# Splitting the rows of a batch 8/8 in turn, against 11/5 by halves of the sequence, with one program branching on the core's parity

**Profile.** The page is one execution under the profiler, slowest core; times in us unless marked ns, Lnnn a source line. Parts: engine busy times, 40 slices in busy tenths (PEclk is TensorE's granted clock), DMA queues, the critical chain, the costliest instruction groups (busy, mean ns, idle before and its releaser), DMA issues.

```text
span 292.3 us, 7370 instructions; the slowest of 8 cores (291.2 to 292.3 us)
## 1 busy us (share of the span) xinstructions
PE 278.6 (95%) x1941; PEld 263.1 (90%) x1941; DVE 227.6 (78%) x619; ACT 121.9 (42%) x282; POOL 169.9 (58%) x334
## 2 busy tenths in 40 slices
PE   8899999899999999999999999999999999999993
PEld 7799769899999999998998999999999887699872
DVE  0887668899896787897796886788987787886665
ACT  2457865733325315405215204204141486665341
POOL 2468987789878768845845844545212108670074
PEclk9999999999999999999999999999999999999998
DMA  6998012000000000000000000000000000010101
GB/s 123 327 252 314 8 65 82 0 3 2 2 1 2 1 2 1 2 0 1 3 0 2 2 0 3 2 1 1 2 0 3 1 0 2 1 38 1 38 18 56
DMA packets 4456, 9.98 MB, mean 34 GB/s; under 512 B 704, under 2 KB 1856, under 8 KB 4288
## 3 DMA queue, kind: packets, MB, share of 16 engines
q1 hardware_dynamic: 4416, 9.52, 10.5%
HBM read 8.47 MB, written 1.05 MB: 33 GB/s over the span
## 4 chain that ended last, share of the span: by engine, by line
PE 77%; DVE 10%; issue 7%; POOL 3%; ACT 1%; DVEq 1%; POOLq 0%; ACTq 0%
PE b_X L108 32%; PE b_F L108 15%; PE c_S L108 5%; PE a_qp L108 4%; PE a_kvp L615 3%; DVE x L1865 2%; PE c_T L1898 2%; PE c_Y L108 2%; PE a_qp L657 2%; PE b_X L1513 2%; DVE c_cmax L1827 2%; PE b_X L1515 1%; PE b_X L1514 1%; POOL x L1772 1%; PE a_misc L650 1%
## 5 line engine op out<-in xcount | busy, mean ns | idle before, releaser
L108 PE MATMUL b_X<-w_lo,b_h2T_hi 128*128 128x384 f32 x224 | 71.3, 318 | 0.0
L108 PE MATMUL b_X<-w_hi,b_h2T_hi 128*128 128x384 f32 x224 | 69.2, 309 | 0.0
L108 PE MATMUL b_X<-w_hi,b_h2T_lo 128*128 128x384 f32 x224 | 68.9, 308 | 0.0
L1399 DVE SCALAR_TENSOR_TENSOR b_acc<-b_X,b_mask,b_acc 128x384 f32<-128x384 f32 x112 | 59.2, 547 | 10.4 <-PE b_X L108 8.0
L108 PEld LDWEIGHTS b_X<-w_lo,b_h2T_hi 128*128 128x128 f32 x224 | 42.1, 188 | 1.2 <-issue 0.8
L108 PEld LDWEIGHTS b_X<-w_hi,b_h2T_hi 128*128 128x128 f32 x224 | 42.2, 188 | 0.2
L108 PEld LDWEIGHTS b_X<-w_hi,b_h2T_lo 128*128 128x128 f32 x224 | 42.1, 188 | 0.0
L1772 POOL TENSOR_TENSOR x<-x,c_term 128x256 f32<-128x256 f32 x24 | 17.7, 739 | 21.9 <-ACT c_term L1812 19.1
L1193 ACT ACTIVATE b_expo<-b_gated 128x16 f32<-128x16 f32 x8 | 1.7, 217 | 45.9 <-DVE b_gated L1378 45.9
L1036 POOL TENSOR_TENSOR b_rstd<-b_ve,minus_half 128x2 f32<-128x2 f32 x24 | 17.7, 736 | 3.6
L1034 POOL TENSOR_SCALAR b_ve<-b_mv 128x2 f32<-128x2 f32 x24 | 5.4, 225 | 21.1 <-DVE b_mv L1283 20.0
(11 more groups left out here) (295 smaller groups left out, 874.2 us busy)
## 6 DMA issues: line engine op xcount, KB each, us to landing
raw_early<-Wkvq SPq DMA_DIRECT2D x4, 384.0 KB, 15.7
w_raw<-Wkvq SPq DMA_DIRECT2D x4, 384.0 KB, 17.0
x<-x_in SPq DMA_DIRECT2D x4, 256.0 KB, 6.1
x<-x_in SPq DMA_DIRECT2D x2, 512.0 KB, 7.6
wo_raw<-Wo SPq DMA_DIRECT2D x1, 1024.0 KB, 5.9
out<-x SPq DMA_DIRECT2D x3, 256.0 KB, 2.5
wo_raw<-W SPq DMA_DIRECT2D x1, 512.0 KB, 9.4
a_w_raw<-W SPq DMA_DIRECT2D x1, 512.0 KB, 12.4
```

What stands on the lines that cost most here:

```text
L108: last = eng.matmul(out, a, b, start=(begin and i == 0), stop=(end and i == n - 1))
L1399: dve.scalar_tensor_tensor(out=acc[:, b % 2, i, 0:w], in0=expert_bank(k)[:, 0:w], scalar=mask[:, b % 2, i, e:e + 1], in1=acc[:, b % 2, i, ...
```

**Old kernel.**

| what | us |
|---|---|
| median of 3 runs | 294.19 (293.98 to 294.66) |
| span of the profiled execution, slowest core | 292.3 |
| spans of the 8 cores | 291.2 to 292.3 |
| PE (TensorE) busy, 1941 matmuls | 278.6 (95%) |
| DVE (VectorE) busy | 227.6 (78%) |
| ACT (ScalarE) busy | 121.9 (42%) |
| POOL (GpSimd) busy | 169.9 (58%) |
| share of the chain that ended last: PE / DVE / issue | 77% / 10% / 7% |

**Reference program.**

```python
# x: 4 batches x 2048 tokens x 256 channels; 16 tiles of 128 tokens per batch
x = x + _L0_attn_ref(_layernorm(x), Wq, Wm, W1, W2, g1, b1, g2, b2)   # linear attention + MLP
x = x + _L0_ffn_ref(_layernorm(x), sim, gates, q_proj, k_proj, v_proj, o_proj)

# _L0_attn_ref: KV and Ksum are sums over all 2048 tokens; the rest goes token by token
msg = einsum('nlhd,nhdv,nlh->nlhv', Q, KV, Z) * L;  msg = msg.reshape(B, L, D) @ Wm
x = x + _layernorm(msg, g1, b1)
x = x + _layernorm(relu(msg @ W1) @ W2, g2, b2)

# _L0_ffn_ref: 8 experts under a routing mask m; D = 128
q = einsum('tc,ecd,te->td', x, q_proj, m)      # k and v in the same way
scores = where(causal, q @ k.T / sqrt(D), min) # causal over the 2048 tokens
attn_out = softmax(scores) @ v
final = einsum('td,edc,te->tc', attn_out, o_proj, m * routing_weights)
```

**Modification.**

- A core with even number ("head") owns tiles 0 to 10 of its batch and does stage 2 for tiles 0 to 11 only (6 blocks). A core with odd number ("tail") owns tiles 11 to 15 and does stage 2 for all 16 tiles (8 blocks).
- The program holds stages 2 and 3 twice, once for each role; every engine reads the core's number and branches after stage 1.
- The queries of both tiles of a block are made where both are owned, none where none is.
- Masking is now by one 128x128 triangle on the diagonal tile, not by a 256-wide bias that differed by core.
- Scores of rows 0 to 9 (head) and 11 to 13 (tail) are made among the steps of stage 2. Those chunks but the last are copied unscaled to SBUF, which frees their bank, and the exponential is taken later over the row.
- Stage 3 works in groups of 4, 4 and 3 tiles (head) or 3 and 2 tiles (tail) in place of 4 and 4. Output products: 44 (head) and 20 (tail) in place of 32. GpSimd takes part in those of the second tile of a pair, except its last.
- All orders of stages 2 and 3 are new texts, without a repeating block.

```diff
-EARLY = {6: (0, 1, 2), 7: (3, 4)}
-EARLY_SLOTS = 5
+HEAD_ROWS, TAIL_ROWS = 11, 5
+HEAD = Role("head", range(0, HEAD_ROWS), 6, (10,), {"feat": (9, 8, 7, 4), "w_raw": (0, 1, 2, 3, 5, 6)})
+TAIL = Role("tail", range(ALL - TAIL_ROWS, ALL), ALL // PAIR_TILES, (14, 15), {"feat": (11, 12), "w_raw": (13,)})
...
+        self.groups = [own[n:n + TILES] for n in range(0, len(own), TILES)] if name == "head" else [own[0:3], own[3:5]]
...
-        def width(i):
-
-            return W3 if i == 0 else KV
+        def width(b, i):
+
+            return W3 if i in own_at(b) else KV
...
+            def attend(k):
+
+                tile, ch = chunks[k]
...
+                if ch > 0:
+                    act.wait_ge(cmax_ready.sem, cmax_ready.at(k))
+                    act.activation(raw_columns(tile, ch), bank[:, 0:w], ACT.Copy).then_inc(bank_read.sem, 1)
+                    return
...
+                act.activation(whole[:, BLOCK:], whole[:, BLOCK:], ACT.Exp, bias=nmax[:, slot:slot + 1], scale=SCALE,
+                               accum_out=t["csum"][:, slot, 1:2]).then_inc(exp_done.sem, 1)
...
-            run(0, PE_START, steps)
-            for b in range(1, BLOCKS):
-                run(b, PE_NEXT if b == 1 else PE_END if b >= END else PE_PLAN, steps)
+            return steps
...
-    BY_POOL = [(1, 3, 5)] * (PAIRS - 1) + [(0, 2, 4)]
...
+        BY_POOL = [n for n, (tile, g) in enumerate(OUT) for pair in pairs
+                   if tile in pair and len(pair) == 2 and tile == pair[1] and g < HALVES - 1]
...
+        def ask(name, engine):
+
+            asked[name] = engine.snap(engine.partition_id() % 2)
...
+        def by_role(name, engine):
+
+            first[name](engine)
+            with engine.If(asked[name] == 1):
+                rest(name, engine, TAIL)
+            with engine.Else():
+                rest(name, engine, HEAD)
...
             @block.tensor
             def _(pe):
-                for stage in stages:
-                    stage["tensor"](pe)
+                by_role("tensor", pe)
```

More of the change, by code:

```diff
@@ L47, with __init__, slot, chunks @@
 SCALE = float(D) ** -0.5
+class Role:
+    def __init__(self, name, own, blocks, late, homes):
+        self.name, self.own, self.blocks, self.late, self.homes = name, own, blocks, late, homes
+        self.groups = [own[n:n + TILES] for n in range(0, len(own), TILES)] if name == "head" else [own[0:3], own[3:5]]
+    def slot(self, tile):
+        return tile - self.own[0]
+    def chunks(self, tile):
+        return list(reversed(range(tile // TILES + 1)))
+    def columns(self, tile, ch):
+        return min(BLOCK, (tile + 1) * P - ch * BLOCK)
+HEAD_ROWS, TAIL_ROWS = 11, 5
+ROWS_MAX = max(HEAD_ROWS, TAIL_ROWS)
+HEAD = Role("head", range(0, HEAD_ROWS), 6, (10,), {"feat": (9, 8, 7, 4), "w_raw": (0, 1, 2, 3, 5, 6)})
+TAIL = Role("tail", range(ALL - TAIL_ROWS, ALL), ALL // PAIR_TILES, (14, 15), {"feat": (11, 12), "w_raw": (13,)})
 class Flag:
@@ L86, in sem @@
     def sem(self, name):
+        if isinstance(self.sems, dict):
+            if name not in self.sems:
+                self.sems[name] = self.sems["stack"].enter_context(self.nc.semaphore(name))
+            return self.sems[name]
         return self.sems.enter_context(self.nc.semaphore(self.prefix + name))
@@ L259, in run @@
         def run(text, steps):
-            for name, _, parts in plan(text):
-                steps[name](*parts)
+            play(steps, text)
         def of_unit(u):
@@ L734 @@
[L734 to L747, removed]
@@ L802, in stage2, with play @@
+def play(steps, text):
+    for name, *parts in (word.split(":") for word in text.split()):
+        steps[name](*(int(n) for n in parts))
+def stage2(nc, t, sems, role):
     x1, feat, ident, route = t["x1"], t["feat"], t["ident"], t["route"]
@@ L806, in stage2 @@
     W = N * P
-    BLOCKS = ALL // N
+    BLOCKS = role.blocks
     CH = N * E
     HEAD = C // HEADS
-    END = min(EARLY)
-    COVERS = range(BLOCKS + 1)
     first = t["first"]
     with ExitStack() as st:
-        c = Ctx(nc, st, "b_", sems)
+        c = Ctx(nc, st, role.name[0] + "b_", sems)
         fz = c.sb("fz", [P, N, C])
@@ L851, in stage2, with own_at, q_bank @@
         h2T_bank = F[1][:, :]
-        k_bank, q_bank = F[2][:, 0:W], F[2][:, W:W + W // 2]
+        k_bank = F[2][:, 0:W]
+        def own_at(b):
+            return [i for i in range(N) if b * N + i in role.own]
+        def q_bank(b, n=None):
+            cols = slice(W, W + len(own_at(b)) * P) if n is None else slice(W + n * P, W + (n + 1) * P)
+            return F[2][:, cols]
         def banks(b):
@@ L934, in stage2 @@
         v_lo_ready = c.flag("v_lo_ready", N)
-        qk_hi_ready = c.flag("qk_hi_ready", 2)
-        qk_lo_ready = c.flag("qk_lo_ready", 2)
+        qk_hi_ready = Tally(c.sem("qk_hi_ready"), [1 + bool(own_at(b)) for b in range(BLOCKS)])
+        qk_lo_ready = Tally(c.sem("qk_lo_ready"), [1 + bool(own_at(b)) for b in range(BLOCKS)])
         def key_product(b):
@@ L971, in cols_of, with early_bank, raw_columns @@
             return slice(b * W, (b + 1) * W)
-        chunks = [(b, chunk) for b in EARLY for slot in EARLY[b] for chunk in slot_chunks(slot)]
-        banks_of_chunks = (0, 3, 0, 3, 0, 3, 1, 0, 3)
-        def early(b, k):
-            with_block, chunk = chunks[k]
-            return (*chunk, F[banks_of_chunks[k]]) if with_block == b else None
-        def run(b, text, steps):
-            for name, ahead, parts in plan(text):
-                if real(b + ahead):
-                    steps[name](b + ahead, *parts)
+        rows = [tile for tile in role.own if tile not in role.late]
+        chunks = [(tile, ch) for tile in rows for ch in role.chunks(tile)]
+        def early_bank(k):
+            return (0, 3, 1)[k % 3]
+        def raw_columns(tile, ch):
+            return t["early_probs"](tile)[:, ch * BLOCK:ch * BLOCK + role.columns(tile, ch)]
         def own(b):
-            return slice(b * P, (b + 1) * P)
+            first_tile = b * N + own_at(b)[0]
+            return slice(role.slot(first_tile) * P, (role.slot(first_tile) + len(own_at(b))) * P)
         def sync(sp):
@@ new lines, in attend @@
+            def attend(k):
+                tile, ch = chunks[k]
+                slot, bank = role.slot(tile), F[early_bank(k)]
+                w = role.columns(tile, ch)
+                dve.wait_ge(s_done.sem, s_done.at(k))
+                if ch == tile // TILES:
+                    dve.tensor_tensor(bank[:, w - P:w], bank[:, w - P:w], t["bias"][:, :], ALU.add).then_inc(causal_done.sem, 1)
+                    dve.wait_ge(causal_done.sem, causal_done.at(rows.index(tile)))
+                dve.tensor_reduce(cmax[:, slot, ch:ch + 1], bank[:, 0:w], AX_X, ALU.max).then_inc(cmax_ready.sem, 1)
+                if ch == 0:
+                    dve.wait_ge(cmax_ready.sem, cmax_ready.at(k))
+                    dve.tensor_reduce(tmax[:, slot:slot + 1], cmax[:, slot, 0:len(role.chunks(tile))], AX_X,
+                                      ALU.max).then_inc(tmax_ready.sem, 1)
+                    dve.wait_ge(tmax_ready.sem, tmax_ready.at(rows.index(tile)))
+                    dve.tensor_scalar(nmax[:, slot:slot + 1], tmax[:, slot:slot + 1], -SCALE, None, ALU.mult).then_inc(nmax_ready.sem, 1)
@@ L1581 @@
-POOL_ATTEND = """out:1:4 out:0:7 out:2:2 out:1:2 out:1:6 sums:0 out:0:6 out:0:4 out:1:7 out:0:2 split:0 split:1 split:2
-    out:0:1 out:3:7 split:3 out:2:4 out:0:3 out:0:5 out:3:6 out:1:1 out:1:3 out:1:5 sums:1 out:0:0 out:2:1
-    out:2:3 out:1:0 out:2:5 out:2:7 out:3:0 out:2:6 out:3:2 out:3:5 out:3:1 out:3:3 out:3:4 out:2:0"""
-def slot_chunks(slot):
-    return [(slot, ch) for ch in reversed(range((slot + 2) // 2))]
-def chunk_width(slot, ch):
-    return min(BLOCK, (slot + 1) * PAIR - ch * BLOCK)
@@ L1596, in slot_columns @@
-def slot_columns(slot):
-    return PAIR * (slot + 1)
-def stage3(nc, t, sems):
+            return steps
+        t["second"] = dict(expert_done=expert_done, combined=combined, qk_lo_ready=qk_lo_ready, v_lo_ready=v_lo_ready,
+                           exp_done=exp_done, rows=rows, blocks=BLOCKS, chunks=chunks, bank_read=bank_read,
+                           last_in_bank=lambda n: max((k for k in range(len(chunks)) if early_bank(k) == n), default=-1))
+        return dict(sync=sync, gpsimd=gpsimd, vector=vector, scalar=scalar, tensor=tensor)
@@ new lines, in stage3, with probs @@
+        if role.name == "tail":
+            pairs = [role.own[0:1], role.own[1:3], role.own[3:5]]
+        OUT = [item for pair in pairs for item in ordered(pair)]
+        FINAL = len(OUT) - 1
+        BY_POOL = [n for n, (tile, g) in enumerate(OUT) for pair in pairs
+                   if tile in pair and len(pair) == 2 and tile == pair[1] and g < HALVES - 1]
+        BY_VECTOR = [n for n in range(len(OUT)) if n not in BY_POOL]
+        def probs(tile):
+            if tile not in LATE:
+                return t["early_probs"](tile)
```

(181 more changed lines are left out.)

671 lines of the change are left out of this document (346 added, 325 removed).

**Forecast.** The prediction took TensorE to bound stages 2 and 3 and the tail core to set the end: -17 us of columns gave 277 us, plus about 2.5 us for branch and stage 3 waits gave 279.5 us, range 275 to 287.

**After the run.** The kernel now needs 1.8% more time.

The changed kernel took 300.0 us (297.56 to 300.43, 4 runs), the kernel before 294.43 us (293.98 to 295.08, 4 runs): a ratio of 1.0175 (95% interval 1.0136 to 1.0215), about 5.2 us slower. The forecast was 279.5 us, with a range of 275 to 287.

What follows compares the result with a forecast made beforehand.

Steps and rivals of the forecast that it cites:

- tail program, fewer columns, all stages: Stages 2 and 3, tail cores: narrower expert products 8.2 us, fewer output products 8.1, smaller causal triangle about 1; sum -17 us.
- read of the core's number and branch: Forecast named only a branch on each engine, with fetches from another place; about 2.5 us together with stage 3's waits.
- time goes with the columns that it streams: Stages 2 and 3: TensorE, busy 49.33 of 50 us, is the bound; about 0.057 us for 128 columns.
- The terms on columns: Tail core: 3 x 48 expert matmuls narrowed, 8.2 us; 12 fewer output products, 8.1 us; causal triangle, about 1 us.
- The output products' share: Stage 3, tail core: 20 output products, not 32; 12 x 3 x 0.225 = 8.1 us saved.
- the strongest way to the other side: New orders leave waits, or the head core hangs on VectorE: TensorE share 90%, not 97%, ends at 296 us; slower 0.05.
- a branch with instructions fetched from another place: A branch on each engine; part of about 2.5 us added, together with stage 3's waits on the tail.
- a stage 3 with fewer products to fill its waits: Tail's stage 3, where TensorE was already idle 1.2 us in 20; part of about 2.5 us added, with the branch.
- The head program: Even cores: two blocks dropped -45 us, queries +13.7, 12 more output products +8.1, smaller triangle about -3; 268 us.

**Why the prediction was wrong.**

The forecast was 279.5 us, 15 us faster; the kernel took 300.0 us, 5 us slower. The main cause is that the tail program, which sets the end, could not turn its fewer matmul columns into time in stage 2: in the kernel before, 13 to 13.7 us of columns taken out of the first five blocks gave 3.1 us. On top it paid about 7 us for new orders and 5 us for a read. In us:

| | forecast | measured |
|---|---|---|
| tail program, fewer columns, all stages | -17 | -17 of columns in the trace |
| of these, not turned into time in the first five blocks | 0 | +10 |
| new orders of blocks 0 to 5 | 0 as likeliest | +7 |
| read of the core's number and branch | +2.5, with the waits of stage 3 | +5 |
| sum | -14.5 | +5 (294.4 to 300.0, ratio 1.0175) |

The measured terms come from different pairs of runs, so their agreement with the sum is good to one or two us at best, and in part luck.

**The step that failed: "time goes with the columns that it streams".** The prediction took every column that TensorE drops as time. It read this from a row in which TensorE is busy 49.33 of 50 us. That shows that TensorE was the last to end; it doesn't show how far behind it the others were. A run narrowed the expert products of the first five blocks in the kernel before, with all orders as they were (the queries of those five tiles are left out). That takes away 5 x 48 matmuls x 0.054 to 0.057 us = 13 to 13.7 us of TensorE and made it only 3.1 us faster (290.87 us against 293.94). From 60 to 100 us TensorE's idle time rose from 0.3 to 3.9 us, on waits of 0.3 to 1.3 us for ScalarE and VectorE, with VectorE busy 33.0 and GpSimd 34.0 us of the 40. The slack of the chain behind TensorE was used up after about a quarter of the columns. That it is this chain of small steps which sets the pace is read from the trace; no run shortened one of them. The prediction also charged this term as if the tail had dropped three tiles evenly. It dropped the queries of the first five blocks (-13.5 us) and added those of a second tile in the last two (+5.4 us), so the saving lay where it could not be had and the cost where TensorE was the limit (in 220 to 240 us it is busy 20.00 of 20 us on core 7).

**The terms on columns were right as counts.** Summed over the traces, the tail program's matmuls stream about 39,000 columns less (506,100 against 545,200), at 0.43 us for 1,000 about 17 us. The output products' share came out in time: from the last expert product to the last matmul 46.7 us against 55.3 us (tail program alone, first blocks in the old order, against the kernel before), 8.6 us less where 8.1 were forecast for 12 products.

**The new orders were named as the strongest way to the other side, and priced as unlikely.** The prediction gave "slower" a chance of 0.05, put the orders at nothing in its sum, and said that a TensorE share of 90% in place of 97% through stages 2 and 3 would end at 296 us. The share fell less (230.7 of the 246.5 us from the start of stage 2 on core 7, 94%, where it had been 98%), and the time was still longer. With the tail program alone on every core (rows of tiles 0 to 10 not computed), putting blocks 0 to 5 back in the old order took the time from 295.87 to 288.62 us; in the whole changed kernel, with TensorE's read behind its warming matmuls, it gave 5.5 us. The mechanism is a wait of TensorE of 3.0 to 3.2 us for the low half of the second block's hidden layer (1.2 us in the old order), four of 1.3 to 2.0 us more, and the clock behind them. VectorE makes that low half, and ahead of it had no pause from 57.5 us on (core 7): the new text puts the split of the next features (`f_low:2`, 0.67 us) in front of it, where the old one has it behind, and two updates of the residual took 1.76 us in place of 0.88 us.

Two cores of the changed kernel's run show what the clock adds. Both run the tail program, begin stage 2 within 0.04 us of each other (46.37 and 46.33 us) and wait the same 3.02 us. First core 1, then core 7 (timeline; start, length):

```profile
62.92 0.35 PE L134 MATMUL tb_F<-w_lo,kT_hi 128*128 128x256 f32 x1 [3.02 <-DVE kT_lo L1479]
63.11 0.28 PE L134 MATMUL tb_F<-w_hi,kT_hi 128*128 128x256 f32 x1
63.23 0.28 PE L134 MATMUL tb_F<-w_hi,kT_lo 128*128 128x256 f32 x1
```

```profile
62.87 0.55 PE L134 MATMUL tb_F<-w_lo,kT_hi 128*128 128x256 f32 x1 [3.02 <-DVE kT_lo L1479]
...
63.44 0.41 PE L134 MATMUL tb_F<-w_hi,kT_lo 128*128 128x256 f32 x1
63.65 0.41 PE L134 MATMUL tb_F<-w_lo,kT_hi 128*128 128x256 f32 x1
```

After the wait core 1 starts a 256-column matmul every 0.12 us and core 7 every 0.21 us: core 7 is at a granted clock of 0.50 (the 1.2 GHz level) from 61.8 to 68.7 us and has 0.87 over 60 to 100 us, core 1 has 1.00 there. Core 7 falls to 0.50 twice more, for 3.4 us each from 85.7 and from 205.2 us, and issued its last matmul 3.9 us later (292.54 against 288.62 us). The Trainium skill, "TensorE: Matmul & The Clock Gate", Part 1, gives a distance of N / 1.2 GHz at the lower clock, by which an estimate for 256 columns is 0.213 us; the trace agrees with 0.21.

**The read had no term in the sum, and the branch was charged where it costs nothing.** The prediction added 2.5 us for a branch with instructions fetched from another place and for a stage 3 with fewer products to fill its waits; it didn't name the read of the core's number. That read, added alone to the kernel before, cost 4.7 us (ratio 1.0161). It stands ahead of TensorE's first matmul and took until 4.2 to 8.0 us, differently on each core. The tail program is the one that follows the branch directly and loses nothing there: TensorE's idle time ahead of stage 2 is 0.59 us with the branch and without. The head program is the one that is jumped to, and there the trace of core 0 shows:

```profile
50.35 0.55 PE L134 MATMUL hb_F<-fT_lo,gw_hi 128*128 128x256 f32 x1 [3.94 <-issue]
```

On the other three head cores the same idle time is 2.1 to 2.9 us. "Runtime: NRT & Kernel Launch" of the Trainium skill, section Instruction fetch mechanics, says that a taken branch outside the pages at hand stalls the engine until its target is fetched. These idle times agree with it, and the side that is not jumped to loses 0.

**The head program** came to 285 to 288 us where 268 was forecast: 4 us for the read, 2.1 to 3.9 us of idle at the jump, a granted clock of 0.50 from 49 to 56 us beside it on core 0, and waits on VectorE in stage 2. It didn't set the end. How much of its gap is the same lack of slack as in the tail was not measured.

**What to carry to other kernels.**

A busy share of 98% says which engine ends last, not by how much: before pricing a saving on it, look for how soon the next engine's chain would end, or narrow that one operation alone in the old kernel and time it. Here a quarter of the columns that were dropped came out as time. A new order of the steps is a change of its own, and wants its own proof in the trace: here it cost 7 us. Reading the core's number ahead of the first matmul was paid for by the slowest core here, 4.7 us, and the branch by the side that was jumped to.

**What the runs showed of the hardware that was not expected.**

- The read of the core's number kept TensorE until 4.25 to 8.02 us on the eight cores in one run of the kernel before with the read added, where the first matmul otherwise starts at 1.4 us. On ScalarE it cost less in that run: its first table load began at 2.55 to 3.89 us in place of 1.34.
- Placed behind 3.3 us of matmuls in the changed kernel the read was hidden but for 0.7 us or less on seven cores, and idled TensorE 4.19 us on the eighth.
- The same 3.02 us of idle TensorE was followed by half clock on one core and by full clock on another of the same run, with the same program and the same start to 0.04 us.
- A VectorE operation with two SBUF operands ran long beside GpSimd: on core 7 of the changed kernel two updates of the residual took 1.76 us (started 58.87 us) while GpSimd's 128x512 product ran from 58.66 to 59.95 us, against 0.88 us for the same two in the kernel before. There VectorE had begun first, at 53.27 us, and it was GpSimd's product, begun at 53.74 us, that ran 1.55 us in place of 1.29.
